# First weight pieces of the second layers requested at the end of the first layers, with one ring count for both stages, and the Gelu table loaded one stage earlier

## What was changed

The four ring semaphores are made once, as `g.ring_in`, and their counts go on from the first stage into the second: `first_piece` of the second stage starts from `g.ring_base`. At the end of the first stage SyncE asks for the four pieces of steps 0 and 1 of the second stage, each as soon as its buffer is free; the second stage skips them. The ring semaphores are no longer among those that GpSimd clears at the start of the second stage. To make room for the semaphores, `h_stored` is counted per row tile instead of per quadrant and row tile. ScalarE does one Gelu of one column into `junk` after its last split of the first stage and before it asks for the first `h_scr` rows.

```diff
+def second_piece(g, br, kt, f, n):
+
+    half = kt % 2 * 256
+    return g.w_second[br * 8 + f:br * 8 + f + n, kt // 2].rearrange("c p x -> p c x")[:, :, half:half + 256]
...
 def phase_first_layers(nc, g):
+        junk = s.sb("junk", [P, 1])
-        w_loaded = [s.sem(f"w_loaded{i}") for i in range(RW)]
+        w_loaded = g.ring_in
-        g.spent = [*w_loaded, zeroed, made, cols_in, ...]
+        g.spent = [zeroed, made, cols_in, ...]
+        g.ring_base = first_piece(ALL)
...
             for k in range(KI):
                 n = first_piece(STEPS + k)
                 load_w(n, wraw[:, n % RW, 0:W], g.w_first[CHUNKS_A - 1, k])
+            for i in range(RW):
+                n = first_piece(ALL) + i
+                load_w(n, wraw[:, n % RW, 0:2 * HW].rearrange("p (c x) -> p c x", c=2),
+                       second_piece(g, 0, i % 2 * KH + i // 2, 4, 2))
             sp.wait_ge(cols_in, 16)
...
-                                           g.h_stored[q * TH + t], 16)
+                                           g.h_stored[half * TH + t], 16)
...
-            for q in range(4):
+            act.activation(junk[:, :], g.tiny[:, :], ACT.Gelu)
+            for half in range(2):
                 for t in range(TH):
-                    act.wait_ge(g.h_stored[q * TH + t], 32 if q < 2 else 16)
+                    act.wait_ge(g.h_stored[half * TH + t], 64 if half == 0 else 32)
...
 def phase_second_layers(nc, g):
     def first_piece(st):
-        return sum(len(W_OF[parts(i)[1]]) for i in range(st))
+        return g.ring_base + sum(len(W_OF[parts(i)[1]]) for i in range(st))
...
-        w_loaded = [s.sem(f"w_loaded{i}") for i in range(RW)]
+        w_loaded, base = g.ring_in, g.ring_base
...
                 for i, (a, b) in enumerate(W_OF[m]):
                     n = first_piece(st) + i
-                    c = br * 8 + 4 * a + (0 if p is None else 2 * p)
+                    if n < base + RW:
+                        continue
                     cs = 4 if p is None else 2
-                    kt = k + KH * b
-                    src = g.w_second[c:c + cs, kt // 2].rearrange("c p x -> p c x")[:, :, (kt % 2) * HW:(kt % 2) * HW + HW]
-                    if n >= RW:
-                        freed(n - RW)
+                    src = second_piece(g, br, k + KH * b, 4 * a + (0 if p is None else 2 * p), cs)
+                    freed(n - RW)
...
-            for q in range(4):
-                for t in range(TH):
-                    act.wait_ge(g.h_stored[q * TH + t], 32)
+            for i in range(2 * TH):
+                act.wait_ge(g.h_stored[i], 64)
...
-            for q in (0, 3):
-                for t in range(TH):
-                    dve.wait_ge(g.h_stored[q * TH + t], 32)
+            for i in range(2 * TH):
+                dve.wait_ge(g.h_stored[i], 64)
...
-        g.h_stored = [s.sem(f"h_stored{i}") for i in range(4 * TH)]
+        g.h_stored = [s.sem(f"h_stored{i}") for i in range(2 * TH)]
+        g.ring_in = [s.sem(f"ring_in{i}") for i in range(4)]
```

More of the change, by code:

```diff
@@ L152, in phase_first_layers @@
         stats_done = s.sem("stats_done")
-        g.spent = [*w_loaded, zeroed, made, cols_in, bias_in, x_summed, w_summed, high, split, used, bank_full, c_made, stats_done, top_read, shift_done, normed]
+        g.spent = [zeroed, made, cols_in, bias_in, x_summed, w_summed, high, split, used, bank_full, c_made, stats_done, top_read, shift_done, normed]
+        g.ring_base = first_piece(ALL)
         block = s.ctx.enter_context(nc.Block(no_gpsimd_drain=True))
@@ L365, in gather @@
                             dve.wait_ge(bias_in, 16 * (br + 1))
-                            dve.wait_ge(g.h_stored[q * TH + t], 16 * br)
+                            dve.wait_ge(g.h_stored[q // 2 * TH + t], 32 * br)
                             if br == 1:
@@ L425, in _ @@
                 dve.wait_ge(bank_full, 2 * NM * TH + t + 1)
-                dve.wait_ge(g.h_stored[2 * TH + t // 2], 32)
+                dve.wait_ge(g.h_stored[TH + t // 2], 64)
                 dve.tensor_tensor(hst[:, t, :], g.ps[:, t, :], bias[:, 0:W], ALU.add).then_inc(top_read, 1)
```

## The program it belongs to

```python
B, IN, HID, D, N = 1024, 2048, 2048, 512, 4      # batch as it is called here
def enc(W1, b1, g, be, W2, b2):
    h = gelu(_ln(x @ W1.T + b1, g, be), approximate=False)
    return (h @ W2.T + b2).reshape(Bsz, N, D)
sr = enc(er_W1, er_b1, er_g1, er_be1, er_W2, er_b2)
si = enc(ei_W1, ei_b1, ei_g1, ei_be1, ei_W2, ei_b2)
...   # attention over N, interference, measurement, giving z
h = jnp.concatenate([z, r_x], axis=1)
h = jnp.maximum(h @ W_top1 + b_top1, 0.0)
...
```

## The kernel as it stood

| what | before |
|---|---|
| median of 3 runs | 2894.48 us |
| lowest, highest | 2890.81, 2894.53 us |
| the profiled execution, own time | 2888.65 us |
| its span | 2886.5 us |
| PE busy, share of the span | 2774.6 us, 96% |
| DVE busy | 2057.7 us, 71% |
| ACT busy | 1290.7 us, 45% |
| mean granted TensorE clock | 0.986 |

### Profiler output for the unedited kernel

One profiled execution on the slowest core, in us unless ns is written; L12 is line 12 of the kernel. 1 busy time (PEld: TensorE's weight loads), 2 busy tenths in 40 slices (PEclk: granted clock), 3 DMA queues, 4 the chain that ended last, 5 costly groups with the idle time before them and its releaser, 6 DMA issues. The chain is left out here.

```text
span 2886.5 us, 41908 instructions
## 1 busy us (share of the span) xinstructions
PE 2774.6 (96%) x15552; PEld 2388.8 (83%) x15552; DVE 2057.7 (71%) x3172; ACT 1290.7 (45%) x1936; POOL 139.9 (5%) x177
## 2 busy tenths in 40 slices
PE   8999999998999999999899999999999899999797
PEld 6888888887788877888799999999999877778686
DVE  5687778773568766688667667766766759999863
ACT  3222432243533244343455545555554655555543
POOL 1000100001001010010101001000000000000000
PEclk9999999999999999999999999999999999999899
DMA  6555565544746867287622232232233454344300
GB/s 248 190 204 187 184 212 186 202 149 160 243 137 216 272 240 256 86 291 265 217 61 59 78 97 58 72 90 71 58 89 86 128 150 99 92 114 125 107 35 11
DMA packets 493712, 420.37 MB, mean 146 GB/s; under 512 B 282272, under 2 KB 397088, under 8 KB 493344
## 3 DMA queue, kind: packets, MB, share of 16 engines
q1 hardware_dynamic: 459168, 341.20, 38.9%
q0 software_dynamic: 17792, 60.89, 5.6%
q10 hardware_dynamic: 16640, 16.78, 1.8%
HBM read 328.62 MB, written 90.18 MB: 145 GB/s over the span
## 5 line engine op out<-in xcount | busy, mean ns | idle before, releaser
L54 PE MATMUL banks<-a_hi 128*128 128x512 f32 x1024 | 399.2, 390 | 13.2 <-DVE a_lo L354 13.2
L55 PE MATMUL banks<-a_lo,a_hi 128*128 128x512 f32 x1024 | 398.8, 389 | 0.0
L56 PE MATMUL banks<-a_hi,a_lo 128*128 128x512 f32 x1024 | 398.8, 389 | 0.0
L54 PE MATMUL banks<-b_hi 128*128 128x512 f32 x896 | 357.0, 398 | 25.6 <-DVE b_lo L775 15.1
L55 PE MATMUL banks<-b_lo,b_hi 128*128 128x512 f32 x896 | 352.6, 394 | 0.0
L56 PE MATMUL banks<-b_hi,b_lo 128*128 128x512 f32 x896 | 352.5, 393 | 0.0
L54 PE MATMUL banks<-sx,g_hi 128*128 128x256 f32 x1024 | 293.5, 287 | 6.3 <-DMA sx<-s_scr 4.5
L56 PE MATMUL banks<-sx,g_lo 128*128 128x256 f32 x1024 | 290.8, 284 | 0.0
L55 PE MATMUL banks<-sx,g_hi 128*128 128x256 f32 x1024 | 290.7, 284 | 0.0
L1626 DVE TENSOR_SCALAR t_ks<-banks,cols 64x256 f32<-64x256 f32 x512 | 236.4, 482 | 51.8 <-PE banks L56 44.5
L54 PEld LDWEIGHTS banks<-a_hi 128*128 128x128 f32 x1024 | 192.6, 188 | 53.5 <-DVE a_lo L354 13.5
(11 more groups left out here) (201 smaller groups left out, 5638.8 us busy)
## 6 DMA issues: line engine op xcount, KB each, us to landing
w_ring<-w_first SPq DMA_DIRECT2D x192, 512.0 KB, 4.2
w_ring<-w_second SPq DMA_DIRECT2D x160, 512.0 KB, 4.8
sx<-s_scr SPq DMA_DIRECT2D x64, 512.0 KB, 4.5
a_scr<-t_at SPq DMA_DIRECT2D x256, 128.0 KB, 2.1
s_axng<-a_scr SPq DMA_DIRECT2D x64, 512.0 KB, 5.3
g_wraw<-w_pieces SPq DMA_DIRECT2D x74, 256.0 KB, 4.5
c<-h_scr ACTq DMA_DIRECT2D x16, 1024.0 KB, 6.7
w_ring<-w_second SPq DMA_DIRECT2D x64, 256.0 KB, 4.9
```

The costliest lines, as they stand in the source:

```text
L54: mm(out, ahi, bhi, start=first, stop=False, **more)
L55: mm(out, ahi, blo, start=False, stop=False, **more)
L56: return mm(out, alo, bhi, start=False, stop=last, **more)
```

## Measured

Change in run time: -0.2%.

| what | before | after |
|---|---|---|
| median of 20 runs | 2892.79 us | 2887.68 us |
| lowest, highest | 2889.89, 2895.89 us | 2883.62, 2891.12 us |
| ratio to before, 95% interval | | 0.998, 0.9974 to 0.9986 |
| span of the profiled execution | 2886.5 us | 2886.4 us |
| mean granted TensorE clock | 0.986 | 0.986 |

What follows compares the result with a forecast made beforehand. Before step 0 of the second stage, the DMA of the first weight pieces ended last, leaving TensorE idle 6.78 us; TensorE was the limit from the second step on. 3.8 + 2.2 = 6.0 us gave 2888.5 us, range 2884.5 to 2893.

Steps and rivals of the forecast that it cites:

- an earlier step 0: Start of the second stage: with DMA and table load off the chain, step 0 starts at 717.56, 3.78 us earlier.
- a step 0 at full clock: Step 0 of the second stage: 5.0 us of products at a mean clock of 0.57 become 2.85, saving 2.2 us.
- kept from step 1 on: After step 1 of the second stage: PE was busy 12.89 of 13 us, so the 6.0 us gain stays.
- the start of the table load as the start of the Gelu: ScalarE at the second stage's start: first Gelu can start where the table load did, 713.79, and ends at 714.99.
- the price of a table load left in the second stage: First Gelu of the second stage: if the table is loaded again there, 1.3 us of the gain is lost.
- a gap of 3 us should not reach that: TensorE before step 0: clock fell nearly 5 us after the transposes, so about 3.0 us idle should not bring 1.2 GHz.
- step 1's own pieces: Second stage: asked for at 713.4 and, at the old delay of 5.4 us, there just in time for step 1.
- a clock that falls elsewhere: Throttle grants 1.2 GHz elsewhere: two more falls of 10 us each cost 10 us against 6, 2898 us; slower had 0.07.
- next pieces that come late beside the row loads: Second stage, pieces after the first: if late beside the row loads, 1 to 3 us more is lost.

## Afterwards

### Why the prediction was right, and where a step failed

The prediction was a gain of 6.0 us, made of 3.8 us from an earlier step 0 and 2.2 us from a step 0 at full clock, to be kept from step 1 on. The measured gain is 5.1 us by the medians of 20 runs (2892.79 to 2887.68), ratio 0.998 with an interval of 0.9974 to 0.9986, so 4.1 to 7.5 us. The direction and the first term were right, and so was what a step 0 at full clock would save; that the clock would stay at full was wrong. Part of the closeness of the time itself is luck: 2888.5 us was counted from a median of 3 runs, 2894.48 us, which lay 1.7 us above the 2892.79 us of 20 runs. This more than covered the 0.9 us by which the gain fell short, and left the forecast 0.8 us from the 2887.68 us measured.

**The main cause of the gain: the first weight pieces of the second layers no longer come late.** In the kernel before, VectorE waited 5.98 us for them, and TensorE's step 0 started 8.72 us after its first transpose; in the changed kernel the pieces were there, the sum began 0.48 us after the first transpose, and step 0 started at 5.01 us, 3.71 us earlier, where 3.78 were forecast. The pieces alone, with the table load left in the second stage, gave 2.43 us at step 0 and 3.23 us at step 1, and 2891.01 us beside 2893.92 us for the kernel before in the same session (ratio 0.9987, 0.9978 to 0.9996).

**The table load counted at step 0 only behind the pieces.** Loaded one stage earlier in the kernel before, with nothing else changed, it gave nothing: 2894.01 us beside 2893.92, ratio 1.0002 (0.9993 to 1.0011), with VectorE still waiting 6.11 us for a DMA. With the pieces early it is worth what it takes: step 0 starts at 6.29 us with the load in place and at 5.01 us without, 1.28 us. The two parts are one chain with two branches that meet at the split of step 0; shortening the shorter branch is free of effect until the longer one is shortened too. The forecast had this right, by taking the start of the table load as the start of the Gelu; it also named 1.3 us as the price of a table load left in the second stage, and 1.28 us were measured at step 0. For the whole kernel this share is not shown: the kernel with the early pieces alone and the changed kernel both reach the first product of the third stage 679.6 us after the first transpose, and the intervals of their ratios overlap. The Trainium skill, in "ScalarE: Activation LUTs", under "What ACT_TABLE_LOAD costs", gives about 1283 ns for the load and about 2.66 us with a drain for each switch of set. This trace agrees on the load, 1.28 us in the row, and differs on the rest: the Gelu began 0.02 us after the load's end, and step 0 moved by 1.28 us.

**The step that failed: "a gap of 3 us should not reach that".** The forecast held that the clock would stay at full through step 0 once TensorE's idle time was cut to about 3 us. It was argued that the clock had fallen nearly 5 us after the transposes, so a gap cut to 3 us would end before it. TensorE was indeed back at 5.01 us after the first transpose, and the clock was still 1.00; it fell all the same to 1.2 GHz, at about 6.5 us, in the middle of step 0. In the kernel before it fell at about 6.7 us (719.3 less 712.62), with the early pieces alone at about 6.5 and with the early table load alone at about 6.7: nearly the same place in all four, though step 0 began at 5.01, 8.72, 6.29 and 8.85 us. Step 0 up to step 1 took 5.27 us instead of 6.03, so the term was 0.76 us and not 2.2; 3.71 and 0.76 make the 4.47 us seen at step 1. The idle gap is a condition of this fall, as filling it shows: with 12 unused products in TensorE's wait the clock stayed at 1.00, step 0 started at 4.93 us, and step 1 at 8.58 us instead of 10.28, so the fall costs the changed kernel 1.70 us at step 1. Step 0 up to step 1 then took 3.65 us, 2.38 less than the 6.03 of the kernel before, so the 2.2 us would have been about right had the clock stayed up. Whether 3 us of idle time do it alone, or only behind the border and the transposes, was not tried. The reasoning had taken the moment at which the clock was seen to fall as a limit up to which a gap is harmless; here the products that followed the gap did not call the fall off. The Trainium skill, in "TensorE: Matmul & The Clock Gate", under "Seeing it yourself", shows a run in which the half clock set in 5.2 us after the last matmul. The traces here have it somewhat sooner: in the kernel before it was about 4.7 us after the last transpose (719.3 less 714.56), and in the changed kernel 4.6 us after it (722.3 less 717.68), though products had been running for the last 1.5 us of that.

**A second flaw did not change the sum.** The forecast read the whole of the slow step 0 of the kernel before as time lost. With 28 unused products in that kernel's wait the clock stayed at 1.00 and nothing was gained: 2896.25 us beside 2893.92, ratio 1.0011 (1.0002 to 1.0020), step 1 at 15.39 us, after a new wait of 2.37 us for VectorE, which waited 4.41 us for the pieces of step 2. Here are the three rows of the kernel before, from its timelines of VectorE and TensorE:

```profile
725.42 0.69 DVE L762 TENSOR_TENSOR b_sums<-w_ring 128x512 f32<-128x512 f32 x1 [4.14 <-DMA w_ring<-w_second]
...
726.63 0.68 DVE L775 TENSOR_TENSOR b_lo<-b_sums,b_hi 128x512 fp32r<-128x512 f32 x1
```

```profile
726.41 1.04 PE L856 MATMUL banks<-ident,c 128*128 128x128 f32 x8
```

The split of step 1 ended at 727.31 and TensorE came free at 727.45, so the branch of the DMA and that of the slow products ended within 0.15 us of each other, and taking away the half clock alone gave nothing. In the changed kernel the clock does pay, 1.70 us, because the early pieces let the next requests go out sooner as well: the sum for step 2 began 12.80 us after the first transpose before, and 4.99 us after it with the change. The forecast had step 1's own pieces asked for at 713.4 and there just in time, which misreads the change: step 1's pieces are among the four early ones. The request at the start of the second stage is for step 2; it went out at 716.94, 1.20 us after the first transpose, and VectorE had no wait for it at 720.73.

**The gain kept from step 1 on.** The forecast let the whole gain stay behind step 1. It was 4.47 us at step 1, 4.53 us near 758, and 3.79 us at the first product of the third stage, 683.44 against 679.65 us after the first transpose. The two profiled spans (2886.5 and 2886.4 us) do not show it, as the first stage of the changed kernel's profiled execution was 3.1 us longer. Part of that lies at the very start, where TensorE waited 13.2 us in the one and 14.2 us in the other for the first operands; in the four experiments, those with and those without the early pieces, it waited 13.9 to 14.2 us. Whether the early requests cost the first stage anything was not tried by itself; the kernel with the early pieces but without the table load reached the second stage at 713.76 us and the one with the table load alone at 713.84, so nothing of 3.1 us is seen. Less that first wait, the three kernels with the early pieces took 699.5, 701.1 and 701.5 us to it and the three others 699.4, 699.7 and 700.2, so a cost of about 1 us is not excluded. The difference between the 4.5 us of the trace and the 5.1 us of the medians is within the interval and stays open.

**The danger named, a clock that falls elsewhere,** did not come: the mean granted clock is 0.986 in both, and in the second stage of both it falls at the same five places, the seam among them, for 3.4 to 6.8 us each time and not for the 10 us assumed. The other risk named, next pieces that come late beside the row loads, did not come at step 2. The sum for step 3 did wait 2.39 us for its pieces, but the split of step 2 behind it then waited 2.67 us for ScalarE, so those pieces did not end last.

### What to carry to other kernels

Where a stage begins, list every input of its first two steps and the time at which each is ready, counted from one mark in the same execution; a part of the wait is worth removing only if it ends last, and what ends second sets how much it gives (here 1.28 us of table load, worth 0 alone and 1.28 us at step 0 behind the early weights). Ask for the first ring pieces of the next stage at the end of the last one, with one count, so that their request does not wait for the border. If TensorE must wait there for a few microseconds, don't count on full clock afterwards just because the wait ends before the clock has been seen to fall. Before filling such a wait with unused products, look for what ends second there: they gained 1.70 us at the next step in the kernel with the early pieces, and nothing in the kernel before.

### What was not expected of the hardware

- The granted clock went to 1.2 GHz 6.5 us after the first transpose in the changed kernel, 1.5 us after TensorE had resumed dense products, and at 6.7 us in the kernel before, where TensorE was still idle. It stayed there from about 722.3 to 725.6 us in the one and 719.3 to 726.1 us in the other. With 12 products of 512 columns that nobody reads in the gap, it did not fall.
- Filling the gap of the kernel before with products kept the clock, and the kernel was slower by 0.02% to 0.20% all the same: full clock ahead of a DMA that was late was worth nothing here.
- Two requests of 256 KB each, for the pieces of step 2, landed at times that differ from kernel to kernel by 0.6 us at the same place (the sum started 12.80, 13.02 and 13.44 us after the first transpose in three kernels that request them in the same way: the one before, that with the table load ahead, and that with the filled wait). Half of that was there before the request: the sum of step 0, which frees the buffers, began at 5.46, 5.59 and 5.75 us. In the kernel with the filled wait these pieces ended last, and the delay was passed on to TensorE.
